# Routing sends inside the attention: eight in every second body, or sixteen in every fourth

### What is the reference?

```python
h = h + _L1_attn_ref(_layernorm(h), Wq, Wkv, Wo, mu, gamma, beta)
x = _layernorm(h)                                  # the mixture's input
gate_probs = softmax(xf @ gate_w + gate_b, -1)
w, idx = jax.lax.top_k(gate_probs, 2)
w = w / jnp.sum(w, axis=-1, keepdims=True)
...
y = jnp.einsum('ne,end->nd', cw, oe)               # two experts of sixteen for each token
```

### What does the change do?

Only GpSimd's list of the attention changes. Before, every even body g from 8 on sends one group, g/2 - 4, ahead of its roots. After, the bodies 10, 14, 18 and 22 send two groups each: group g/2 - 5 ahead of the roots, and group g/2 - 4 behind them, as the last thing in the body. Body 24 sends group 8, as before.

```diff
@@ -2123,7 +2123,9 @@
 
                 p = g // 2 - 2
                 if g % 2 == 0:
-                    if p >= 2:
+                    if p >= 3 and p % 2 == 1:
+                        r.send(pool, p - 3)
+                    if p - 2 == r.NG - 4:
                         r.send(pool, p - 2)
                 else:
                     if 0 <= p < r.NG:
@@ -2148,6 +2150,8 @@
                     ln1.inverse_root(pool, g + 2)
                 if exists(g - 1):
                     ln2.inverse_root(pool, g - 1)
+                if g >= 10 and g % 4 == 2:
+                    r.send(pool, g // 2 - 4)
 
             steps(pool, body)
```

### What did one profiled run look like?

The page is one execution under the profiler, slowest core; times in us unless marked ns, Lnnn a source line. Parts: engine busy times, 40 slices in busy tenths (PEclk is TensorE's granted clock), DMA queues, the critical chain, the costliest instruction groups (busy, mean ns, idle before and its releaser), DMA issues. The chain is left out here.

```text
span 2211.9 us, 46828 instructions
## 1 busy us (share of the span) xinstructions
PE 1936.6 (88%) x16570; PEld 1347.4 (61%) x16570; DVE 1528.3 (69%) x3461; ACT 1261.0 (57%) x2263; POOL 966.1 (44%) x874
## 2 busy tenths in 40 slices
PE   5899999979998999999999997998888888577771
PEld 4678887845554566666666654666655666356651
DVE  5534445348886999999999985777766666565654
ACT  2445446445553677767776775776665565235551
POOL 0000000015543888888888883014344334545552
PEclk9999999979999999999999999999998899698885
DMA  8861000069920000000000000000000000246654
GB/s 297 324 219 30 20 30 11 1 236 412 413 101 11 11 11 10 10 10 10 10 10 10 10 10 25 2 2 12 11 14 19 11 12 11 68 148 182 171 156 171
DMA packets 87388, 178.55 MB, mean 81 GB/s; under 512 B 25917, under 2 KB 63214, under 8 KB 77846
## 3 DMA queue, kind: packets, MB, share of 16 engines
q1 hardware_dynamic: 78646, 160.11, 21.2%
q0 software_dynamic: 6624, 12.70, 1.7%
q10 hardware_dynamic: 1920, 3.11, 0.4%
HBM read 82.00 MB, written 94.86 MB: 80 GB/s over the span
## 5 line engine op out<-in xcount | busy, mean ns | idle before, releaser
L1219 POOL TENSOR_TENSOR b_pool_c<-b_pool_b 128x512 f32<-128x512 f32 x384 | 491.5, 1289 | 110.3 <-ACT b_pool_b L1146 63.0
L1146 ACT ACTIVATE b_pool_b<-b_pool_a,c_b 128x1024 f32<-128x1024 f32 x384 | 436.7, 1150 | 176.6 <-DVE b_pool_a L1382 152.6
L1382 DVE TENSOR_TENSOR b_pool_a<-b_p_s,c_shares 128x1024 f32<-128x1024 f32 x384 | 454.6, 1217 | 49.6 <-PE b_p_s L985 47.5
L983 PE MATMUL b_p_s<-c_x_hi,c_w_hi 128*128 128x512 f32 x384 | 296.0, 771 | 1.8 <-DVE b_pool_a L1382 1.8
L990 PE MATMUL b_p_y<-b_pool_c,c_w 128*128 128x512 f32 x384 | 196.6, 593 | 0.0
L990 PE MATMUL b_p_p<-b_pool_c,c_w 128*128 128x512 f32 x384 | 194.8, 591 | 0.0
L646 POOL TENSOR_TENSOR d_ln_rstd<-d_ln_var,d_ln_power 128x2 f32<-128x2 f32 x48 | 33.8, 704 | 315.9 <-DVE d_ln_var L642 315.8
L248 POOL COPY a_work<-a_vec 128x64 f32<-128x64 f32 x4 | 1.2, 302 | 376.0 <-PE a_p_A L339 222.9
L2632 POOL DMA_INDIRECT e_again<-e_by,e_xb x111 | 109.6, 987 | 109.7 <-ACT e_by L2606 74.8
L984 PE MATMUL b_p_s<-c_x_lo,c_w_hi 128*128 128x512 f32 x384 | 153.4, 400 | 0.0
L1271 DVE TENSOR_TENSOR b_pool_b<-b_p_s,b_decay 96x384 f32<-96x384 f32 x256 | 124.6, 546 | 41.6 <-PE b_p_s L854 41.4
(11 more groups left out here) (352 smaller groups left out, 4699.9 us busy)
## 6 DMA issues: line engine op xcount, KB each, us to landing
slots<-b_pool_c SPq DMA_DIRECT2D x55, 1040.0 KB, 25.5
e_wb<-e_weights SPq DMA_DIRECT2D x111, 164.0 KB
band_scratch<-a_work SPq DMA_DIRECT2D x16, 1024.0 KB, 5.4
a_work<-band_scratch SPq DMA_DIRECT2D x16, 1023.5 KB, 8.0
a_raw<-in_Wc SPq DMA_DIRECT2D x16, 512.0 KB, 3.8
e_xb<-slots SPq DMA_DIRECT2D x111, 65.0 KB
c_shares<-c_share_lists SPq DMA_DIRECT2D x12, 512.0 KB, 3.9
e_yb<-e_again SPq DMA_DIRECT2D x12, 512.0 KB, 6.0
```

What stands on the lines that cost most here:

```text
L983: nc.tensor.matmul(p_h[q % SLOTS][:, 0:WIDE], w1_hi[:, q, :], x_hi[s][:, :], start=True, stop=False)
L1146: nc.scalar.activation(hid[q % SLOTS][:, :, :], gelu_in[q % SLOTS][:, :, :], ACT.Gelu, bias=b1[:, q:q + 1]).then_inc(s_ge, 1)
L1219: nc.gpsimd.tensor_tensor(both[q % SLOTS][:, :], hid[q % SLOTS][:, 0, :], hid[q % SLOTS][:, 1, :], ALU.add).then_inc(s_bo, 1)
L1382: v.tensor_tensor(gelu_in[q % SLOTS][:, :, :], p_h[q % SLOTS][:, 0:WIDE].unsqueeze(1).to_broadcast([128, 2, WIDE]), shares[s][:, :, :], AL ...
```

### What were the times without the change?

| | before |
|---|---|
| time, median of 3 | 2208.13 us |
| lowest and highest | 2208.08 and 2216.4 us |
| the profiled execution: time, span | 2213.87 us, 2211.9 us |
| busy in the span: TensorE, VectorE, ScalarE, GpSimd | 1936.6, 1528.3, 1261.0, 966.1 us |
| the 96 sends: first and last start, median of one | 1513.6 us, 1955.0 us, 972 ns |

### What was predicted before the run?

TensorE was taken to bound the attention's bodies. Eight batches at 9 us made 72 us before and after; earlier send starts gave -3 us, hence 2205 us, range 2190 to 2224.

### Faster or slower?

The edit hardly moved the run time (+0.42%).

The changed kernel is slower: 2225.37 us against 2216.50 us, the medians of 23 runs of each, a ratio of 1.0042 (95% interval 1.0031 to 1.0053), or about 9 us. The profiled execution has a span of 2222.0 us against 2211.9 us; 6.5 us of the difference lie in the bodies that the change touches, 3.1 us ahead of the attention, where the code is the same, and 0.5 us behind it. The start of the attention scatters by 5 us over the eight traces of this study, so the 3.1 us tell nothing of the change.

The account below looks back on a forecast made before the run.

Parts of the forecast that it names:

- price a batch of eight sends alike in every body: Attention bodies: eight sends cost about 9 us wherever they stand, so eight batches cost 72 us before and 72 us after.
- a change of -3 us: Attention bodies with sends: starts up to about 0.75 us earlier, put at -0.4 us a batch, -3 us together.
- a side remark: Odd bodies: sends beside VectorE's own routing work of 4 us disturb less, 2190 us; faster given 0.30.
- The base: Attention bodies: one without sends takes 19 us, one with eight sends 28 us, so eight sends cost about 9 us.
- new wait: Odd bodies: GpSimd's rows done about 15.5 us in instead of 5.7, ahead of TensorE's 17.4; no new wait, by 2 us.
- the strongest way to a slower kernel: Four odd bodies: TensorE waits for GpSimd's normalised rows, bodies grow by 5 us each, 2228 us; slower given 0.24.

### Why was the prediction wrong?

**The step that failed** was to price a batch of eight sends alike in every body. The prediction took it that the other engines hardly advance while sends run, about 9 us for each batch wherever it stands: 72 us before and 72 us after. In the two profiled executions the four batches that left even bodies saved 32.9 us, and the same four cost 42.6 us at the start of odd bodies: 10.7 us each and not 8.2.

The forecast had a change of -3 us; measured was a ratio of 1.0042 (1.0031 to 1.0053), about +9 us. The time itself, 2225.37 us against 2205 us forecast and a range of 2190 to 2224, is off by some 20 us: 12 us of that are the change, the other 8 us are the base, which was 2208.13 us in three runs and 2216.50 us in 23.

**The main cause** is that the moved sends now run beside VectorE's routing work. While GpSimd issues sends, TensorE's signals to ScalarE and VectorE are posted late, and they are later still where VectorE works through the statistics, choice and masks at the start of the odd body. Before, ScalarE's first reading of the scores began 4.3 us behind the first send; in the moved batches it began 8.7, 10.1, 8.7 and 7.3 us behind it. Two runs show that VectorE's work is a reason. With the choice and masks taken out of those odd bodies and done in the even body before, that reading began after 2.1 us instead of 10.1, and the three full odd bodies shrank from 28.8, 30.9 and 28.9 us to 26.0, 26.8 and 26.4 us; the fourth, shorter one did not shrink. With 3.7 us of idle work added to VectorE beside the sends of the kernel before, it began after 7.1 us instead of 4.3, and the kernel became slower by a ratio of 1.0074 (1.0048 to 1.0099), although VectorE stood idle for 7.3 us behind the added work. A mere lack of time on VectorE is not it: in the changed kernel, too, VectorE stood idle for 8.7 us behind its routing work.

**Why a later signal makes the body longer:** the last signals come free some 11.6 us behind the first send in either kind of body. What TensorE, ScalarE and VectorE got done until then is saved. In an even body one round of signals passes at 4 to 7 us, and TensorE is through its next products when the sends end; in the odd bodies TensorE still waits at 1691.6, 12.3 us behind the first send, for ScalarE's answer to its first ones. This is read from the rows and was not tested by itself. Against it stands one run: with all of VectorE's routing work moved behind its second pair of products, the first reading came after 3.5 us, but the three full odd bodies took 31.9 to 32.5 us, since the statistics then came late and TensorE waited some 3 us for GpSimd's rows. An early signal alone was thus not enough.

**The sign of a side remark was wrong.** The prediction held it possible that sends beside VectorE's routing work of 4 us disturb less, and gave 2190 us for that. The opposite was measured: the work fitted into VectorE's own idle time, but made another engine's signals later.

**The base was mis-sized.** The forecast took 19 us for a body without sends, from an odd one, and so 9 us for a batch. An even body without sends takes 20.2 us, so that a batch cost 8 us there. That alone changes no sum, but it hid that the odd body was the one with nothing to spare: VectorE busy for 17.46 of 19 us, against 14.3 of 20.2 us in an even one.

**What held.** The sends that no longer wait for VectorE's shares started 0.6 to 0.8 us earlier, and the four even bodies that keep their batch became shorter by 3.2 us together; 3 us for all batches had been forecast. (Of the 3.2 us, 1.9 us lie in the first of the four, so this agreement is in part luck.) GpSimd's roots, rows and counts, 10 us later in the odd bodies, made no new wait: in body 15 the rows were done at 1693.6 and TensorE came for them at 1699.6 without idle time, and it had none in the other three bodies. The prediction had named such a wait as the strongest way to a slower kernel, at 2228 us; that this lies near the measured time is luck, since the cause was another.

**Place, not merging.** With three of the four moved batches put at the start of the next even bodies instead, also behind GpSimd's roots, the odd bodies were back at 19.0 us and the ratio to the kernel before was 0.9988 (0.9973 to 1.0003). That undoes the loss, so the sends behind the roots as such cost nothing that this ratio shows.

**What stays open.** Why sends hold up TensorE's signals, and why VectorE's work makes them later, is not shown, only that they do. It is not even shown that the signals alone are late: with the second batch 12 us into the odd body TensorE itself stopped twice for about 1 us between matmuls that wait for nothing. And one body with eight sends, the 24th, took 11.7 us in seven of the eight traces, with TensorE's recorded signals on time. Nor is it VectorE being busy at any time: with the second batch 12 us into the odd body, where VectorE does the attention's own work, a batch cost 7.0 to 8.6 us. Nor do the sends themselves take longer: 0.97 us each with VectorE busy or idle. The Trainium skill (SBUF — State Buffer, "SBUF: two separate sides") describes that some VectorE operations lock GpSimd out of a shared port, so that it cannot write the descriptors and its DMAs come late. Those equal 0.97 us do not show such a lock. The same section says that TensorE and ScalarE never wait on anyone at their ports. It is said of ports, and no run here shows whether a port has a part in TensorE's late signals. Of the 9 us, 6.5 us are placed in bodies; the rest is within what two executions differ by.

### What carries over to other kernels?

Before moving work into the idle time of an engine, look at what the other engines do in that stretch: the four batches cost 10.7 us beside VectorE's routing work and 8.2 us where VectorE stood idle, though no result was waited for in a new place. A cost read in one kind of loop body holds for that kind alone; bodies of another kind need a row of their own, with and without the work. Work that hides in a full-speed body, as VectorE's routing does in a 19.0 us body without sends, is best kept out of the bodies that are held up: moved from the odd bodies with sends into even bodies with sends, which are held up as well, it gave 9.0 us and took 8.4 us.

### What did the runs show of the hardware?

- While GpSimd issued indirect DMAs, eight in 10 us, TensorE's signals reached the other engines late in the full bodies, by up to 10 us; signals of VectorE and ScalarE in the same stretch came within 0.2 us where the trace records them.
- That does not hold in every body: in body 24, also with eight sends in 10 us, TensorE's recorded signals came on time (within 0.05 us) in seven of eight traces. In the eighth, where 16 sends ran almost without a pause, ScalarE waited 11.04 us there.
- TensorE itself can be held up as well: beside sends it stopped for 0.99 and 0.97 us between matmuls that wait for nothing.
- With the sends at the start of a full body the delayed signals come free together 11.5 to 11.9 us behind the first send, 1.5 to 1.9 us behind the end of the last one. Before that, single ones get through, the first at 2.1 to 4.3 us with VectorE idle and at 7.1 to 10.1 us with VectorE's short instructions beside the first sends.
- A body with sends also lost clock, part of it at the lower of TensorE's two levels after the engine had stood waiting: 0.82 and 0.78 granted in the mean of two of them, 1.00 in the bodies without, where TensorE is busy for over nine tenths of the time.
